# Turning the gathered rows of routed tiles by DMA instead of by TensorE

**Profile.** One profiled execution on the slowest core, in us unless ns is written; L12 is line 12 of the kernel. 1 busy time (PEld: TensorE's weight loads), 2 busy tenths in 40 slices (PEclk: granted clock), 3 DMA queues, 4 the chain that ended last, 5 costly groups with the idle time before them and its releaser, 6 DMA issues.

```text
span 1659.4 us, 25384 instructions; the slowest of 8 cores (1632.0 to 1659.4 us)
## 1 busy us (share of the span) xinstructions
PE 1562.9 (94%) x8771; PEld 754.2 (45%) x8771; DVE 716.8 (43%) x1291; ACT 503.7 (30%) x679; POOL 418.8 (25%) x382
## 2 busy tenths in 40 slices
PE   4999999869998999989989999999999998999995
PEld 2444444334443444434434444444444544444442
DVE  4998777344554545457622222222222222222221
ACT  4887333032222222211112322322222222222221
POOL 1000000000000000001034545544455444544541
PEclk9999999999999999999999999999999999999998
DMA  9999999797698887999373334385343387444454
GB/s 200 223 208 154 166 110 110 112 278 172 201 193 256 197 209 213 162 164 259 133 235 62 61 76 77 47 229 186 74 78 64 65 214 213 63 72 77 62 120 121
DMA packets 101707, 245.45 MB, mean 148 GB/s; under 512 B 35022, under 2 KB 35406, under 8 KB 98896
## 3 DMA queue, kind: packets, MB, share of 16 engines
q0 software_dynamic: 72352, 146.94, 50.5%
q1 hardware_dynamic: 24624, 88.50, 16.8%
q10 hardware_dynamic: 4608, 8.39, 1.4%
HBM read 612.03 MB, written 115.87 MB: 439 GB/s over the span
## 4 chain that ended last, share of the span: by engine, by line
PE 75%; DMA 10%; DVE 8%; issue 5%; ACT 1%; POOL 0%; DVEq 0%; ACTq 0%; SPq 0%; POOLq 0%
PE PY L692 13%; PE PH L667 13%; PE PC L667 13%; PE PA L477 7%; PE PY L598 5%; PE PC L477 5%; PE PH L579 5%; PE PH L588 4%; DMA x_cache<-xc 2%; DVE wbuf L771 2%; PE PA L547 2%; PE ptb L654 2%; PE rt L679 2%; DMA xc<-we_cache,widx 1%; DMA w<-we_cache,widx 1%
## 5 line engine op out<-in xcount | busy, mean ns | idle before, releaser
L384 POOL DMA_INDIRECT w<-we_cache,widx x172 | 173.3, 1007 | 343.0 <-PE PY L692 167.8
L692 PE MATMUL PY<-w,hb 128*128 128x512 bf16 x1104 | 250.5, 380 | 2.4 <-ACT hb L1237 1.4
L477 PE MATMUL PA<-w,xT 128*128 128x512 bf16 x1024 | 234.8, 383 | 3.6 <-DVE w L783 3.6
L667 PE MATMUL PH<-w,xc 128*128 128x512 bf16 x824 | 194.6, 379 | 3.1 <-ACT xc L1228 1.5
L1036 DVE TENSOR_TENSOR hr<-h1s,PH 128x512 bf16<-128x512 f32 x69 | 47.4, 688 | 347.3 <-PE PH L667 342.4
L667 PE MATMUL PC<-w,xc 128*128 128x512 bf16 x824 | 194.7, 379 | 0.0
L1103 DVE TENSOR_SCALAR xo<-PY,entw 128x512 f32<-128x512 f32 x138 | 103.5, 751 | 181.1 <-PE PY L692 168.8
L692 PEld LDWEIGHTS PY<-w,hb 128*128 128x128 bf16 x1104 | 105.4, 98 | 117.6 <-issue 4.0
L477 PEld LDWEIGHTS PA<-w,xT 128*128 128x128 bf16 x1024 | 98.2, 98 | 120.2 <-issue 9.2
L1228 ACT ACTIVATE xc<-ptb 128x1024 bf16<-128x1024 bf16 x69 | 70.7, 1024 | 254.7 <-PE ptb L654 249.3
L1237 ACT ACTIVATE hb<-rt 128x1024 bf16<-128x1024 bf16 x69 | 70.7, 1024 | 202.1 <-PE rt L679 202.1
(11 more groups left out here) (146 smaller groups left out, 1640.4 us busy)
## 6 DMA issues: line engine op xcount, KB each, us to landing
xc<-x SPq DMA_DIRECT2D x64, 512.0 KB, 8.9
x_cache<-xc SPq DMA_DIRECT2D x32, 512.0 KB, 10.2
xo<-x_cache SPq DMA_DIRECT2D x32, 512.0 KB, 7.5
out<-xo SPq DMA_DIRECT2D x32, 512.0 KB, 5.4
we_cache<-ew1t POOLq DMA_DIRECT2D x6, 2048.0 KB, 39.1
we_cache<-ew3t POOLq DMA_DIRECT2D x6, 2048.0 KB, 41.8
we_cache<-ew2t POOLq DMA_DIRECT2D x6, 2048.0 KB, 45.9
ln_cache<-xc ACTq DMA_DIRECT2D x32, 256.0 KB, 8.5
```

The costliest lines, as they stand in the source:

```text
L384: g.indirect_dma_start(out=wb[3 * a + m][:, :], out_offset=None, in_=we_hbm[m][:, :], in_offset=IOA(ap=widx[:, j:j+1], axis=0), bounds_che ...
L477: ins = t.matmul(dst[:, h*512:(h+1)*512], xT_v[:, c, i*128:(i+1)*128], wv[w][:, c, h*512:(h+1)*512], start=(c == 0), stop=(c == KC - 1))
L667: ins = t.matmul(banks[half], xgT_v[:, c, :], wv[3 * a + m][:, c, half*512:(half+1)*512], start=(c == 0), stop=(c == KC - 1))
L692: ins = t.matmul(PY[h], hT_v[:, j, :], wv[3 * a + 2][:, j, h*512:(h+1)*512], start=(j == 0), stop=(j == KC - 1))
```

**Starting point.**

- time, median of 3: 1663.28 us (1662.21 to 1663.35)
- profiled execution: 1661.34 us, span of its slowest core 1659.4 us
- spans of the eight cores: 1632.0 to 1659.4 us
- TensorE matmul busy: 1562.9 us, 94%
- VectorE, ScalarE, GpSimd busy: 43%, 30%, 25%
- chain that ended last: PE 75%, DMA 10%, DVE 8%, issue 5%
- DMA queue of GpSimd (q0): 146.94 MB, 50.5% of 16 engines
- DMA queue of SyncE and ScalarE (q1): 88.50 MB, 16.8% of 16 engines

**Computes.**

```python
x = x + ffn(layernorm(x))          # per core: 4096 rows of 1024

def ffn(xt):                       # 6 experts, the best 2 of each row
    ge = normalized_top2(sigmoid(xt @ gate_w.T))
    for e in range(6):
        h = silu(xt @ ew1[e].T) * (xt @ ew3[e].T)
        y = y + ge[:, e:e+1] * (h @ ew2[e].T)
    z = (silu(xt @ fc1.T) * (xt @ fc2.T)) @ fc3.T
    return y + z
```

**Modification.** The eight TensorE transposes of the gathered rows and ScalarE's eviction of them are gone; SyncE issues one DMA transpose per tile, from `xg` to `xgT`. The hidden rows are still turned by TensorE. `xg`, `xgT`, `hr` and `hT` now have four buffers each, which lie in `xT`, unused by then; the selection matrices get buffers of their own, and the clearing of `xg` is dropped. Four gathers are issued at once at the start. The DMA transposes stand on SyncE's queue behind the last store of the shared expert.

```diff
-        xgT = [xc[:, 5*DM+i*512:5*DM+(i+1)*512].bitcast(BF16) for i in range(2)]
-        hT = [hb[:, i*DM:(i+1)*DM] for i in range(2)]
-        xg = [xc[:, 4*DM+i*512:4*DM+(i+1)*512].bitcast(BF16) for i in range(2)]
-        xg += [hb[:, (2+i)*DM:(3+i)*DM] for i in range(2)]
+        sel = [sb(f"sel{i}", [128, DM], BF16) for i in range(2)]
-        hr = [sb(f"hr{i}", [128, DM], BF16) for i in range(2)]
+        xg = [xT_v[:, i, 0:DM] for i in range(4)]
+        xgT = [xT_v[:, i, DM:2*DM].rearrange("p (c t) -> p c t", c=KC) for i in range(4)]
+        hr = [xT_v[:, 4 + i, 0:DM] for i in range(4)]
+        hT = [xT_v[:, 4 + i, DM:2*DM].rearrange("p (c t) -> p c t", c=KC) for i in range(4)]
...
             @block.sync
...
+                def turn_rows(n):
+                    i, k = n % 4, n // 4
+                    y.wait_ge(s_xg[i], 16 * (k + 1))
+                    if n >= 4:
+                        y.wait_ge(t_h3, U_R0 + 2 * (n - 3))
+                    y.dma_start_transpose(out=xgT[i], in_=xg[i]).then_inc(s_xgT[i], 16)
+
+                turn_rows(0)
+                turn_rows(1)
+                for n in range(2, NR):
+                    turn_rows(n)
...
             @block.gpsimd
...
                 def rows(n):
                     if n >= 4:
-                        g.wait_ge(t_xtr, n - 3)
+                        g.wait_ge(s_xgT[n % 4], 16 * (n // 4))
...
-                rows(0)
-                rows(1)
+                for n in range(4):
+                    rows(n)
...
             @block.tensor
...
-                def row_transposes(n):
-                    t.wait_ge(s_xg[n % 4], 16 * (n // 4 + 1))
-                    if n > 0:
-                        t.wait_ge(s_xgt, n)
-                    for c in range(KC):
-                        ins = t.transpose(ptb[:, c*128:(c+1)*128],
-                                          xg[n % 4][:, c*128:(c+1)*128], ident)
-                    ins.then_inc(t_xtr, 1)
...
                 def routed_h(n):
-                    t.wait_ge(s_xgt, n + 1)
+                    t.wait_ge(s_xgT[n % 4], 16 * (n // 4 + 1))
...
-                row_transposes(0)
                 for n in range(NR):
                     routed_h(n)
-                    if n + 1 < NR:
-                        row_transposes(n + 1)
-                    if n > 0:
+                    if n >= 1:
                         routed_y(n - 1)
-                    hidden_transposes(n)
+                    turn_hidden(n)
                 routed_y(NR - 1)
...
             @block.scalar
...
-                def row_evict(n):
-                    s.wait_ge(t_xtr, n + 1)
-                    if n >= 2:
-                        s.wait_ge(t_h3, U_R0 + 2 * (n - 1))
-                    s.activation(out=xgT[n % 2], in_=ptb[:], func=AF.Identity,
-                                 bias=0.0, scale=1.0).then_inc(s_xgt, 1)
```

More of the change, by code:

```diff
@@ L195, in build_program @@
         iota = cbf[:, 384:512]
-        selA = [hr[i][:].rearrange("p (m r) -> p m r", m=8) for i in range(2)]
+        selA = [sel[i][:].rearrange("p (m r) -> p m r", m=8) for i in range(2)]
         selB = [xT_v[:, g, 0:8*NV*NR].rearrange("p (m k j) -> p m k j", m=8, k=NV)
                 for g in range(8)]
+        xg = [xT_v[:, i, 0:DM] for i in range(4)]
+        xgT = [xT_v[:, i, DM:2*DM].rearrange("p (c t) -> p c t", c=KC) for i in range(4)]
+        hr = [xT_v[:, 4 + i, 0:DM] for i in range(4)]
+        hT = [xT_v[:, 4 + i, DM:2*DM].rearrange("p (c t) -> p c t", c=KC) for i in range(4)]
         lists = rt[:, 0:NV*NR].rearrange("p (k j) -> p k j", k=NV)
@@ L235, in build_program @@
         s_yst = sem("s_yst")
+        s_xgT = [sem(f"s_xgT{i}") for i in range(4)]
+        s_hT, t_htr = sem("s_hT"), sem("t_htr")
         s_xo = [sem(f"s_xo{i}") for i in range(4)]
@@ L249, in build_program @@
         s_aself, s_rstd = sem("s_aself"), sem("s_rstd")
-        s_hT, t_htr = sem("s_hT"), sem("t_htr")
-        s_sig, s_silu, s_xgt = sem("s_sig"), sem("s_silu"), sem("s_xgt")
+        s_sig, s_silu = sem("s_sig"), sem("s_silu")
         t_tr, t_q, t_gq, t_k, t_gk = (sem("t_tr"), sem("t_q"), sem("t_gq"), sem("t_k"),
@@ L255, in build_program @@
         t_wvr, t_r, t_g, t_pos = sem("t_wvr"), sem("t_r"), sem("t_g"), sem("t_pos")
-        t_h1, t_h3, t_y, t_xtr = sem("t_h1"), sem("t_h3"), sem("t_y"), sem("t_xtr")
-        g_xg = sem("g_xg")
+        t_h1, t_h3, t_y = sem("t_h1"), sem("t_h3"), sem("t_y")
         with nc.Block() as block:
@@ L418, in _ @@
                     g.wait_ge(s_ln2st[p], 16 * (NT // 2))
-                for p in range(2):
-                    g.memset(xg[p], 0.0).then_inc(g_xg, 1)
-                g.wait_ge(g_xg, 2)
                 g.wait_ge(s_ent, 1)
-                rows(0)
-                rows(1)
+                for n in range(4):
+                    rows(n)
                 g.wait_ge(t_h1, U_R0)
@@ L430, in _ @@
                 weights(NRB, 2)
[L431 to L435, removed]
                 def nxt(n):
@@ L456, in _ @@
                         add_rows(n - 2)
-                add_rows(NR - 2)
-                add_rows(NR - 1)
+                for n in range(NR - 2, NR):
+                    add_rows(n)
                 g.wait_ge(s_yst, 16 * NR)
@@ L647, in _ @@
                             list_sums(SUM_Y[n, k])
-                def row_transposes(n):
-                    t.wait_ge(s_xg[n % 4], 16 * (n // 4 + 1))
-                    if n > 0:
-                        t.wait_ge(s_xgt, n)
-                    for c in range(KC):
-                        ins = t.transpose(ptb[:, c*128:(c+1)*128],
-                                          xg[n % 4][:, c*128:(c+1)*128], ident)
-                    ins.then_inc(t_xtr, 1)
                 def routed_h(n):
                     a, u0, k = stream(ORD[n]), U_R0 + 2 * n, step_in_stream(ORD[n])
-                    xgT_v = xgT[n % 2].rearrange("p (c t) -> p c t", c=KC)
-                    t.wait_ge(s_xgt, n + 1)
+                    t.wait_ge(s_xgT[n % 4], 16 * (n // 4 + 1))
                     for m, banks, done, inc in ((0, H1, s_silu, t_h1), (1, H3, s_hb, t_h3)):
@@ L666, in routed_h @@
                             for c in range(KC):
-                                ins = t.matmul(banks[half], xgT_v[:, c, :],
+                                ins = t.matmul(banks[half], xgT[n % 4][:, c, :],
                                                wv[3 * a + m][:, c, half*512:(half+1)*512],
@@ L670, in routed_h, with turn_hidden @@
                             ins.then_inc(inc, 1)
-                def hidden_transposes(n):
+                def turn_hidden(n):
                     t.wait_ge(s_hb, U_R0 + 2 * (n + 1))
@@ L679, in hidden_transposes @@
                         ins = t.transpose(htb[:, c*128:(c+1)*128],
-                                          hr[n % 2][:, c*128:(c+1)*128], ident)
+                                          hr[n % 4][:, c*128:(c+1)*128], ident)
                     ins.then_inc(t_htr, 1)
@@ L684, in routed_y @@
                     a, k = stream(ORD[n]), step_in_stream(ORD[n])
-                    yu = Y_R0 + 2 * n
-                    hT_v = hT[n % 2].rearrange("p (c t) -> p c t", c=KC)
                     t.wait_ge(s_we[a][2], 16 * (k + 1))
@@ L689, in routed_y @@
                     for h in range(2):
-                        t.wait_ge(s_yev, yu + h - 1)
+                        yu = Y_R0 + 2 * n + h
+                        t.wait_ge(s_yev, yu - 1)
                         for j in range(KC):
-                            ins = t.matmul(PY[h], hT_v[:, j, :],
+                            ins = t.matmul(PY[h], hT[n % 4][:, j, :],
                                            wv[3 * a + 2][:, j, h*512:(h+1)*512],
@@ L1084, in _, with weigh @@
                             route_first()
-                v.wait_ge(s_ent, 1)
[L1086 to L1105, removed]
+                def weigh(n):
+                    w = entw[:, ORD[n]:ORD[n]+1]
+                    for h in range(2):
+                        yu = Y_R0 + 2 * n + h
+                        v.wait_ge(t_y, yu + 1)
+                        if h == 0 and n >= 4:
+                            v.wait_ge(s_yst, 16 * (n - 3))
+                        elif h == 0:
+                            v.wait_ge(s_xost[n], 16 * NSUB)
+                        v.tensor_scalar(out=yo[n % 4][:, h*512:(h+1)*512], in0=PY[h],
+                                        scalar1=w, scalar2=None, op0=OP.mult
+                                        ).then_inc(s_yev, 1)
+                v.wait_ge(s_ent, 1)
+                for n in range(NR):
+                    for half in range(2):
+                        if half == 0 and n >= 4:
+                            v.wait_ge(t_htr, n - 3)
+                        hidden(U_R0 + 2 * n + half, hr[n % 4][:, half*512:(half+1)*512], 0)
+                    if n >= 1:
+                        weigh(n - 1)
+                weigh(NR - 1)
             @block.scalar
@@ L1243, in _ @@
```

(8 more changed lines are left out.)

**After the run.** New time over old: 1.0075, so slower.

The changed kernel takes 1676.62 us (median; 1673.31 to 1678.34), where the kernel before took 1663.21 us beside it: ratio 1.0075, 95% interval 1.0053 to 1.0098. It is slower, by less than 1% but clear of the noise.

A forecast was written before the change was run, and what follows sets the result against it. The prediction took TensorE to set the pace in the routed part; 30 us saved in the tiles less 4 us for the start and weight changes gave 26 us, so 1637 us, with a range of 1628 to 1672 us.

The forecast's parts named there:

- 69 tiles give back 69 x 0.44 = 30 us: Routed part: without the eight ptb transposes TensorE advances 0.44 us per tile, 30 us over 69 tiles.
- the gap at the second tile: Start of the routed part: the 4.19 us gap for gathered rows at the second tile may go.
- the steady stretch has room on the DMA engines: Steady tiles: DMA engines are busy for 0.37, so about 7 us of each 11.25 us period are free.
- TensorE waits there for one DMA, some 5 us: Start of routed part: first transposes follow the shared part's last store; some 5 us, estimated from a store's 8.5 us.
- At weight changes a few us are lost: Weight changes in the routed part: the DMA share is 0.76, and a few us are lost there.
- Four buffers leave some 30 us of lead: Routed tiles: rows are gathered about three tiles ahead; four buffers leave the DMA transpose some 30 us of lead.
- The forecast's rival, a transpose that is always slow (12 us): Every routed tile: turned 256 KB takes 12 us, adding 52 us over 69 tiles, 1715 us; chance of slower 0.23.

**Why the prediction was wrong.**

The forecast was 1637 us, a gain of 26 us: 30 from the tiles, less 4 for the start and the weight changes together. The kernel became 0.75% slower (0.53% to 0.98%), some 12 us. On the mean of the eight cores, one profiled run each, the terms came out so: 32.7 us gained in the tiles, 27.6 lost at the weight changes, 20.1 lost at the start, 0.6 in the tail.

**The main cause.** The DMA transposes run on the same 16 DMA engines as the weight loads, 2 MB per buffer. While loads are in flight, a transpose that lands in 3.1 us otherwise takes 20 us (start, behind stores that are late beside the loads as well) to 36 and 40 us (weight changes on the slowest core), and TensorE waits for the rest. The kernel before turned the rows on TensorE, which needs no DMA engine between the gather and the product. Without the reloads of later weights the changed kernel took 0.983 of the kernel before and its routed tiles fell by 30.9 us, from 781.8 to 750.9 (mean of eight cores); the same edit in the kernel before saved its tiles only 3.3 us (over the whole span and all runs 9.6 us, against 33.9 in the changed kernel). With the first loads held until two transposes had landed, the wait at the start fell from 22.0 to 5.5 us. With both edits the changed kernel took 0.9755 of the kernel before. At the weight changes the transpose's form is part of the cause: with a plain copy of the same bytes no core waited for its rows there.

**"69 tiles give back 69 x 0.44 = 30 us": right.** The period fell from 11.25 to 10.81 us, and with the reloads of later weights left out of both kernels the tiles took 750.9 us in place of 783.6, which is 32.7 us less; the gap at the second tile, 4.2 us before on the slowest core, went as was thought possible. That the steady stretch has room on the DMA engines was right too: there a transpose landed in 3.1 us at the median and TensorE never waited.

**"TensorE waits there for one DMA, some 5 us": the mechanism right, the size wrong.** The start grew by 20.1 us (1.9 to 22.0). Some 5 us is what the transpose costs behind the last store with no loads beside it: with the first loads held back the start was 5.5 us. The other 16.5 us come from 6 MB of weights for the second stream, issued at 840.8, 842.1 and 847.6 us on the slowest core, just before the first transpose at 848.1. Beside these loads the last store, issued at 847.7 on the transposes' own queue, took 16.9 us to land, and the turned rows came 3.5 us after it; with the loads held back that store took 3.3 us. The trace of the kernel before had shown this. Its view of the DMA from 840 to 870 us has SyncE's last stores, on the queue that the transposes were to use:

```profile
out<-xo SPq DMA_DIRECT2D x2, 512.0 KB, 20.0
```

The median of that store over the whole kernel is 5.4 us; here it took 20.0, beside the second stream's first loads. The price was taken from a median of another stage (8.5 us for 256 KB), not from the stage in which the new transfer was to stand.

The Trainium skill, "DMA: Bandwidth & Descriptors", section "Issuing engines are not separate DMA queues", says that DMAs started by different engines run on the same 16 DMA engines and interleave. The trace agrees as to the sharing: a store on SyncE's queue took 20.0 us beside loads on GpSimd's, where its median is 5.4.

**"At weight changes a few us are lost": the failing step.** They cost the changed kernel's tiles 30.9 us, and the kernel before 3.3. The DMA share of 0.76 that the forecast read is a mean over 70 us; within it there is a stretch in which the engines are full. The row below is the kernel before, the 40 slices of its DMA line from 1080 to 1150 us, 1.75 us each; it is at 9 (90% or more) from the sixth slice to the thirty-first, some 45 us on end:

```profile
DMA  9500099999999999999999999999999871015000
```

A transfer that is issued there finds little room, whatever the mean says. After the change, the transpose that TensorE waited for at the first weight change was in flight from 1105.5 to 1142.0 us. These are the two queues from 1106 to 1142 us, packets, MB and share of 16 engines, GpSimd's first:

```profile
q0 software_dynamic: 1203, 11.11, 96.5%
q1 hardware_dynamic: 1117, 0.28, 4.1%
```

In packets the two moved nearly one for one, in bytes 40 to one: the transpose's packets are some 250 B each, 1056 of them for a tile, and those on GpSimd's queue, most of them weights, some 9 KB. So the tile's 0.26 MB took as long as 11 MB of the other queue. A plain copy of the tile has 144 packets; beside loads it landed within 13 us on the cores where that can be read.

**"Four buffers leave some 30 us of lead": too little.** The lead was there: the gather for the tile that stalled was issued at 1098.4 us, 29 us before TensorE wanted its rows at 1127.4. But gather and transpose take their time one after another, 7.0 and 36.5 us. With eight buffers no core waited for turned rows at a weight change, and the tiles took 767.3 us in place of 781.8; without reloads they took 750.9. Of the 16.4 us between, TensorE waited 12.2 for weights (2.7 with four buffers). Whether the transposes delay the weights, or TensorE only comes to them sooner, was not told apart. The time came to 1.0026 of the kernel before above all because the start stayed: 25.6 us, against 1.9 in the kernel before.

**The forecast's rival, a transpose that is always slow (12 us),** did not come about: the median is 3.1 us. The loss came in three places, not in every tile.

**Clock.** After the gaps of 15 and 17 us the next eight matmuls took 3.57 us in place of 1.89, near the lower level of 1.2 GHz; the granted clock of 1080 to 1150 us was 0.88 on the mean, where it had been 1.00 in the kernel before. That adds about 1.7 us and more to each gap.

**What stays open.** At the start a plain copy in place of the transpose took 20.6 us, like the transpose, and came 3 us after a store that itself took 18.1. Whether the rows waited there for the stores ahead of them or for the loads directly was not told apart, as holding the loads back freed both. Nor is one packet for one a rule for all transfers: the longest copy of core 0 landed in 13 us, from 1114.6 to 1127.5 us, and its 144 packets passed beside 415 of the other queue:

```profile
q0 software_dynamic: 415, 3.62, 92.9%
q1 hardware_dynamic: 144, 0.26, 5.3%
```

No run changed the size of the packets alone.

**What to carry to other kernels.**

When work moves from an engine to a DMA, price it in the stages where the DMA queues are fullest, by a transfer on the same queue in that very stage, and not by a median over the kernel or by a mean share: one late landing on the critical chain costs more than many tiles save (15 and 17 us of waiting here, against 0.44 us a tile). A prefetched transfer that needs a second transfer behind it has the sum of both as its latency, and its lead must cover that sum beside the largest load that can be in flight. Where a bulk load has no hurry, holding it until the small, urgent transfer has landed is a cheap first remedy: it took the wait at the start from 22.0 to 5.5 us here, at the cost of 6.6 us in the tiles after it (4.2 where no later weights were loaded). By itself it brought the changed kernel level with the kernel before, at 1.0004 of its time.

**What the runs showed of the hardware.**

A transpose is not a copy to the DMA engines. In 900 to 1000 us, where SyncE's queue carried nothing but nine tiles, the changed kernel and then the kernel with plain copies show (packets, MB, share of 16 engines):

```profile
q1 hardware_dynamic: 9504, 2.36, 13.4%
```

```profile
q1 hardware_dynamic: 1296, 2.36, 6.2%
```

For the same bytes that is 1056 packets of some 250 B per tile in place of 144, and packets that took 1.49 us of all 16 engines (13.4 us / 9) in place of 0.69. From issue to landing the median is 3.1 us in place of 2.3. The Trainium skill, "Advanced Engine Details and Errata", section "X-Bar Transpose (TRN2)", states that "TRN2 transpose DMAs are as fast as regular DMAs"; the measurement differs, by a factor of 2.2 in the packets' time and of 1.3 in the time to landing, and it decides.

When loads are in flight the difference grows. In the 36 us in which a transpose was in flight at the first weight change, its queue moved 1117 packets and the weights' queue 1203; the longest landing after 900 us was 39.8 us for a transpose and 13.0 for a copy.

SyncE also pays. This is the time that it took to issue one, in ns, minimum, median and maximum on core 7, first the transpose, then the copy:

```profile
L340 SPq DMA_TRANSPOSE xT<-xT x69: 1217/1218/17225, 848.1 to 1616.2; - x69
L340 SPq DMA_DIRECT2D xT<-xT x69: 464/465/772, 847.6 to 1598.5; - x69
```

The 17.2 us stood beside weight loads. It is not the main cause: the transpose that landed after 36.45 us had been issued in 1.42.
